# The last store of an attention–convolution–whitening chain, issued as two halves by partitions from two queues

**Profile.** How to read it: one execution, slowest core, us unless ns; L and a number is a source line. 1 busy time by engine, 2 the same in 40 slices (tenths; PEclk the granted TensorE clock), 3 DMA queues, 4 the chain that set the end, 5 groups by cost and what they waited for, 6 DMA issues and landing times. The chain is left out here.

```text
span 63.4 us, 2134 instructions
## 1 busy us (share of the span) xinstructions
PE 55.5 (88%) x803; PEld 34.3 (54%) x803; DVE 46.4 (73%) x125; ACT 43.2 (68%) x139; POOL 20.9 (33%) x61
## 2 busy tenths in 40 slices
PE   5996999599989989995999998999899999999900
PEld 2353363275633425451645485499667997954500
DVE  0069998698967789599896776999479978577530
ACT  0823299999998699979989898780039454178820
POOL 5000773730654708368120009308203050035000
PEclk9999999999999999999999999999999999999999
DMA  0888961000000000000000000000000000000044
GB/s 0 234 260 200 302 260 44 0 0 10 0 0 0 5 0 0 0 10 5 0 5 0 0 0 0 10 0 10 0 0 0 10 0 10 0 0 0 0 156 174
DMA packets 2169, 2.71 MB, mean 43 GB/s; under 512 B 368, under 2 KB 1520, under 8 KB 2160
## 3 DMA queue, kind: packets, MB, share of 16 engines
q1 hardware_dynamic: 1872, 2.39, 12.0%
q10 hardware_dynamic: 288, 0.20, 1.0%
HBM read 2.06 MB, written 0.52 MB: 41 GB/s over the span
## 5 line engine op out<-in xcount | busy, mean ns | idle before, releaser
L542 ACT ACTIVATE bank<-bank,negmax 128x256 f32<-128x256 f32 x20 | 9.0, 452 | 1.0 <-DVE negmax L1081 0.5
L721 PE MATMUL bank<-const-bfloat16-1.0 128*64 128x512 bf16 x60 | 8.8, 433 | 0.8 <-PEq L1402 0.8
L567 ACT ACTIVATE probs<-bank 128x512 f32<-128x512 f32 x16 | 8.6, 589 | 0.5 <-PE bank L804 0.5
L838 PE MATMUL both<-probs,vt 128*64 128x256 f32 x56 | 7.7, 390 | 0.0
L1081 DVE TENSOR_REDUCE negmax<-bank 128x2 f32<-128x512 f32 x10 | 6.8, 686 | 1.0 <-PE bank L779 0.7
L542 ACT ACTIVATE both<-both,negmax 128x256 f32<-128x256 f32 x12 | 5.4, 447 | 1.8 <-DVE negmax L1081 1.8
L371 POOL TENSOR_TENSOR cut<-cut 64x256 f32<-64x256 f32 x7 | 4.3, 611 | 6.2 <-DVE cut L1093 5.3
L946 PE MATMUL bank<-hi,taps 64*64 64x225 f16 (+2 forms) x126 | 5.9, 267 | 0.1
L946 PE MATMUL bank<-lo,taps 64*64 64x225 f16 (+2 forms) x126 | 5.9, 266 | 0.0
L721 PEld LDWEIGHTS bank<-const-bfloat16-1.0 128*64 128x64 bf16 x60 | 3.5, 120 | 3.5 <-issue 1.6
L946 PEld LDWEIGHTS bank<-hi,taps 64*64 64x64 bf16 x126 | 5.0, 107 | 0.6 <-issue 0.4
(11 more groups left out here) (167 smaller groups left out, 121.3 us busy)
## 6 DMA issues: line engine op xcount, KB each, us to landing
cw<-conv_w SPq DMA_DIRECT2D x2, 288.0 KB, 4.4
x<-x_in SPq DMA_DIRECT2D x4, 128.0 KB, 2.7
out<-res SPq DMA_DIRECT2D x2, 256.0 KB, 2.1
kst<-consts SPq DMA_DIRECT2D x1, 428.0 KB, 5.9
aw<-attn_w ACTq DMA_DIRECT2D x1, 128.0 KB, 2.5
aw<-attn_w SPq DMA_DIRECT2D x1, 128.0 KB, 3.4
half<-select SPq DMA_DIRECT2D x1, 96.0 KB, 2.9
kst<-consts SPq DMA_DIRECT2D x1, 64.5 KB, 3.2
```

Source lines behind the costliest of these rows:

```text
L542: nc.scalar.activation(part, part, ACT.Exp, bias=negmax[:, i % 2, n:n + 1], accum_out=total[:, i % 2, n:n + 1]).then_inc(total_out, 1)
L567: nc.scalar.activation(probs[:, i % 2, g], pb_t[g][:].rearrange("p (t n) -> p t n", t=CH), ACT.Exp).then_inc(exp_out, 1)
L721: mm(bank[lanes(h)], filler[:, lanes(h)], filled, start=True, stop=True)
L838: last = mm(mixed(i)[g * C:(g + 1) * C], vt[:, i % 2, t, g * C:(g + 1) * C], probs[:, i % 2, g, t, :], start=(t == 0 and i < ITERS - 1), s ...
```

**Timings so far.**

- time, median of 2 runs (lowest to highest): 65.22 us (65.15 to 65.29)
- the profiled execution: its own time / its span in the profile: 65.2 us / 63.4 us
- granted TensorE clock, whole span: full
- busy share: TensorE matmul / VectorE / ScalarE / GpSimd: 88% / 73% / 68% / 33%
- DMA: packets, bytes, mean rate: 2169, 2.71 MB, 43 GB/s
- last two of 40 slices: DMA busy, rate: 4 tenths, 156 and 174 GB/s

**Computes.**

```python
x = _L0_conv_ref(x, ...)     # gamma * attention(x) + x
x = _L1_conv_ref(x, ...)     # x + attention(x)
x = _L2_conv_ref(x, ...)     # conv(relu(bn(conv(relu(bn(x)))))) + x
x = _L3_conv_ref(x, ...)     # below

def _L3_conv_ref(x, weight, bias):
    ...
    cov = jnp.einsum('cqn,cpn->cqp', perm, perm) / N
    L = jnp.linalg.cholesky(cov + EPS * jnp.eye(4, dtype=x.dtype))
    z = jax.scipy.linalg.solve_triangular(jnp.swapaxes(L, -1, -2), perm, lower=False)
    ...
    out = jnp.einsum('pqc,qbchw->pbchw', weight, z) + bias[:, None, :, None, None]
    return jnp.transpose(out, (1, 0, 2, 3, 4)).reshape(B, C, H, W)
```

**Change tried.** The first store is as before. The second is cut by partitions: SyncE stores partitions 0 to 63 of its 512 columns, and ScalarE, after its last bias addition and a wait for all results of both engines, stores partitions 64 to 127 from its own queue. SyncE waits for three completions in place of two.

```diff
@@ SyncE @@
                 both_pieces = slice(2 * n * N, 2 * n * N + 2 * N)
-                sp.dma_start(out[:, both_pieces], res[:, both_pieces]).then_inc(stored, 16)
-            sp.wait_ge(stored, 32)
+                some = slice(0, P) if n == 0 else lanes(0)
+                sp.dma_start(out[some, both_pieces], res[some, both_pieces]).then_inc(stored, 16)
+            sp.wait_ge(stored, 48)
@@ ScalarE @@
                 nc.scalar.activation(result(n, 0), pb_out[n][0][:, 0:P], ACT.Identity,
                                      bias=prm[:, P_BIAS3:P_BIAS3 + 1]).then_inc(res_act, 1)
+            act.wait_ge(res_act, len(PIECES))
+            act.wait_ge(res_dve, len(PIECES))
+            act.dma_start(out[lanes(1), 2 * N:], res[lanes(1), 2 * N:]).then_inc(stored, 16)
```

**Estimate beforehand.** The landing of the last stores, limited by the 16 DMA engines, was taken as the bound. Transfer 0, issuing 0 and one more parallel completion, at most 0.1 us, gave 65.2 us, range 64.9 to 65.6 (8 in 10).

**Effect.** Run time went up by 0.76%.

The changed kernel is slower by 0.76%: the ratio of its time to that of the kernel before is 1.0076, 95% interval 1.0059 to 1.0093, which is 0.5 us of 65.2. It took 65.64 to 65.81 us, the kernel before 65.07 to 65.29 us beside it; the profiled execution took 65.54 us with a span of 63.8 us.

A forecast was written before the change was run, and what follows sets the result against it.

The forecast's parts named there:

- What bounds the end: At the kernel's end: landing of the two stores, back to back through 16 DMA engines, 0.52 MB at about 390 GB/s.
- transfer 0: Second store's transfer: splitting it changes nothing, since the other queue adds no bandwidth and no byte is removed; 0 us.
- Issuing 0: Issue of the second store's halves: already hidden behind the first store's transfer, ScalarE's running beside SyncE's; 0 us.
- the slack: Before the second store's transfer: either half may reach the engines 0.2 us earlier or later without moving the end.
- The shorter completion: After the last data: each queue has less to finish, winning at most 0.1 us of 0.35 us before the landing.
- The slower side: ScalarE's half lands 0.4 us later because its queue is slower, giving 65.6 us; slower by over 2% had chance 0.01.

**Why the prediction was wrong.**

The main cause of the 0.5 us: a store of 64 neighbouring partitions, 0 to 63 or 64 to 127, moves at about half the rate of one that is spread over all 128. The whole second store, 256 KB, had needed 0.82 us from its first packet to its last. With the halves cut by partitions, from two queues, SyncE's half of 128 KB alone needed 0.81 us, at 190 to 230 GB/s where the full-width store had 394 GB/s and with the engines fully busy for most of it, and both halves together needed 1.14 us. With the same cut and one queue they moved at 174 to 220 GB/s, and the ratio was 1.0077; with 64 even and 64 odd partitions in place of the two neighbouring halves they moved at 358 to 369 GB/s, and the ratio was 1.0009.

How much each part took is read from the packets of the profiled executions, counted from the last result, so that what lies ahead of the stores plays no part:

| second store | last result to its first packet, us | first to last packet, us | last result to end of span, us |
|---|---|---|---|
| one store, SyncE (the kernel before) | 1.12 | 0.82 | 2.67 |
| one store, ScalarE | 1.09 | 0.84 | 2.74 |
| cut by columns, both queues | 1.13 | 0.89 | 2.75 |
| even and odd partitions, both queues | 1.27 | 0.84 | 2.86 |
| neighbouring halves, both queues (the changed kernel) | 1.26 | 1.14 | 3.13 |
| the same, halves exchanged | 1.25 | 1.14 | 3.12 |
| neighbouring halves, one queue | 1.25 | 1.40 | 3.38 |

Each row is one execution. Of the changed kernel's 3.13 - 2.67 = 0.46 us, 0.32 is the transfer and 0.14 the later start.

The forecast was no change that matters, 65.2 us in a range of 64.9 to 65.6; the changed kernel takes 65.64 to 65.81 us and is slower clear of the interval. Point by point:

- What bounds the end was named rightly: the two stores, which go through the 16 DMA engines back to back. The last result was even earlier than before, and the end moved with the last data (from 62.7 to 63.0 us).
- The step that failed is "transfer 0". It said that 0.52 MB at about 390 GB/s are 1.34 us, that the other queue adds no bandwidth and that no byte is removed. Bytes and engines did stay the same, but the 390 GB/s had been measured on stores of all 128 partitions and were carried over to stores of 64. A packet of 2 KB took 153 ns on average in SyncE's half, in place of 86. At the old rate this half would have taken 128 KB / 390 GB/s = 0.34 us; it took 0.81. The term was 0.32 us and not 0, and not more only because ScalarE's half, behind it, ran at 84 ns a packet.
- "Issuing 0" failed too, by less. It allowed that a half may come 0.2 us later without moving the end. A 64-partition store takes 0.53 to 0.59 us to issue in place of 0.35, and its first packet comes 1.18 us after the start of its issue where a full-width store has 0.84, so 0.34 us later: 0.14 more than the slack. Even and odd halves, which have the same late start and the full rate, cost 0.09% with an interval of 0.2% below to 0.4% above, or up to 0.26 us, so that these 0.14 us are seen in the traces and not proved by the times.
- The shorter completion, at most 0.1 us, was not found: from the last packet to the last landing it is 0.35 us in the changed kernel and 0.34 in the one before.
- The slower side was argued from ScalarE's queue, with a landing 0.4 us later and 65.6 us. The time came out near that by luck. ScalarE's half did land after 2.7 us, yet a store of full width from the same queue lands after 2.2 us and the kernel with it takes 65.3 us. The half is late because it waits behind the other, slow one: its first packet comes 0.61 us after the other's.

This is what the Trainium skill states on its page "SBUF — State Buffer", section "Door 1: The DMA port swizzle (why `[64,N]` ≈ `[32,N]`)": the rate of a DMA depends on how many of the 16 ports of on-chip memory its partitions reach, and 0 to 63 reach only the 8 even ones, 64 to 127 only the 8 odd ones. The traces agree: 184 GB/s for partitions 64 to 127 alone, 174 to 220 GB/s for one half after the other, and 358 to 369 GB/s for even or odd partitions, which by that map reach all 16. That the ports are the reason is the page's account; the runs show the rates. The Trainium skill's page "DMA: Bandwidth & Descriptors", section "Rules for kernel authors", advises against two transfers of disjoint partition halves because they serialize. The traces agree, as ScalarE's half started 0.61 us into the 0.81 us of SyncE's; and the cut cost more than nothing, 0.76% of the kernel, or 0.5 us beside a store that had taken 0.82 us to transfer.

What stays open: why the issue of a 64-partition store takes 0.2 us longer; why the two halves, which lie on different partitions and were issued within 0.01 us of each other, did not run side by side at the full rate between them (the even and odd halves went one behind the other as well, 0.34 us apart); and why the second of them is fast. That its data were read ahead is an inference. With one queue the second half, issued 0.58 us after the first, stayed slow at 138 ns a packet, but whether for the queue or for the later issue was not tried.

**What to carry to other kernels.**

Do not cut a store into neighbouring halves of the partitions. If it must be cut, cut by columns, so that every piece still covers all 128 partitions; even and odd partitions kept the rate as well. Loads were not tried. When the last transfers run back to back on busy DMA engines, a second issuing queue has nothing to win, as the cut by columns showed with a ratio of 1.0009. Read the DMA share and the GB/s together: a share of 1.13 at 230 GB/s looked as busy as 1.04 at 394 GB/s, and here it was the shape of the store that made the difference.

**What the runs showed of the hardware.**

- The issue time of these stores went with the shape and not with the bytes: 0.35 us for 128 partitions x 2 KB and for 128 partitions x 1 KB (0.37 from ScalarE), 0.53 to 0.59 us for 64 partitions x 2 KB, neighbouring or not, on either queue, with or without a neighbour issuing.
- Packets of 1 KB cost little here: the stores cut by columns ran at 292 to 341 GB/s, 0.90 x 16 x 1024 B / 292 GB/s = 50 ns a packet against 86 ns for 2 KB. The second store took 0.89 us in place of 0.82.
- Of two neighbouring halves issued together from two queues the one of SyncE's queue went first, at 153 and 156 ns a packet, and the one of ScalarE's behind it at 84 ns, whichever partitions it held.
- The first packet of a store came 0.84 us after the start of its issue with 128 partitions and 1.18 to 1.20 us after it with 64, neighbouring or not.
